# Three small attentions: stages moved within the period, and one signal split in two

## What was changed

Offsets move: in dca the copy of the normed input from -12 to -11, and a stage "squares" (squares on ScalarE, their sums on VectorE) leaves "heads" and goes to -9, one slot ahead; in causal input copy, projection, copy of queries and keys and padding one slot later, the copy in one instruction instead of two; in rope the addition and its statistics one slot earlier. Each kind gets a list of its own for the order within a slot. Padded queries and padded keys are signalled apart, and the turning waits only for its own. The causal value product no longer waits for the tanh of the same period; instead the product that feeds the tanh waits for the values to be read.

```diff
             if seg:
-                OFF.update(copy_x=-12, project=-9, heads=-8, rstd=-8, pads=-6, turn_av=3 * NS + 1, attended=3 * NS + 1,
+                OFF.update(copy_x=-11, project=-9, squares=-9, heads=-8, rstd=-8, pads=-6, turn_av=3 * NS + 1, attended=3 * NS + 1,
                            turn_out=4 * NS, out=4 * NS + 1, add=4 * NS + 2)
             elif causal:
-                OFF.update(copy_x=-12, project=-10, heads=-9, pads=-7, turn_av=3 * NS + 1, attended=3 * NS + 1,
+                OFF.update(copy_x=-11, project=-9, heads=-8, pads=-6, turn_av=3 * NS + 1, attended=3 * NS + 1,
                            turn_out=4 * NS, out=4 * NS + 1, add=4 * NS + 2, mod=4 * NS + 3)
             else:
                 OFF.update(copy_x=-16, project=-13, heads=-12, pads=-7, turn_av=2 * NS + 2, attended=2 * NS + 2,
-                           turn_out=2 * NS + 5, out=2 * NS + 6, add=2 * NS + 7, stats=2 * NS + 7)
+                           turn_out=2 * NS + 5, out=2 * NS + 6, add=2 * NS + 6, stats=2 * NS + 6)
...
-                STAGES = [("attended", NG), ("add", 1), ("turn_max", 2), ("score", NS), ("turn_av", NG), ("rstd", 2 * seg),
-                          ("copy_x", 1), ("score_t", NS), ("av", NS), ("pad_max", 1), ("turn", 4), ("turn_out", 1), ("out", 1), ("mod", int(causal)),
-                          ("project", 1), ("value", 1), ("heads", 2), ("pads", 1 + seg), ("stats", int(kind == "rope"))]
+                TIMES = dict(score=NS, score_t=NS, av=NS, turn=4, turn_max=2, turn_av=NG, attended=NG, rstd=2, pads=1 + seg)
+                if seg:
+                    ORDER = ("score_t", "turn_max", "score", "turn_av", "attended", "rstd", "copy_x", "av", "add", "pad_max", "turn", "heads",
+                             "turn_out", "out", "project", "pads", "squares", "value")
+                elif causal:
+                    ORDER = ("score_t", "turn_max", "score", "turn_av", "attended", "copy_x", "av", "add", "pad_max", "turn", "heads",
+                             "turn_out", "out", "value", "project", "mod", "pads")
+                else:
+                    TIMES["heads"] = 2
+                    ORDER = ("turn_max", "score", "score_t", "av", "turn_av", "attended", "copy_x", "add", "pad_max", "turn", "heads",
+                             "turn_out", "out", "project", "value", "pads", "stats")
+                STAGES = [(name, TIMES.get(name, 1)) for name in ORDER]
...
                     def value(b, n, r):
 
                         before = OFF["add"] // NS + 1
                         if not (isinstance(b, int) and b < before):
                             pe.wait_ge(x_done.sem, x_done.at(b - before, 1))
-                            if causal:
-                                pe.wait_ge(qT_sb.sem, qT_sb.at(b - before, 1))
+                        if causal and not (isinstance(b, int) and b <= before):
+                            pe.wait_ge(qT_sb.sem, qT_sb.at(b - before - 1, 1))
...
                     def turn(b, n, r):
 
-                        if n == 0:
-                            pe.wait_ge(qk_pad.sem, qk_pad.at(b, 1))
+                        if n % 2 == 0:
+                            pe.wait_ge(qk_pad.sem, qk_pad.at(b, n // 2 + 1))
...
                     def mod(b, n, r):
 
                         pe.wait_ge(x_done.sem, x_done.at(b, 1))
+                        later = (OFF["mod"] - OFF["value"]) // NS
+                        if not isinstance(b, int) or b + later < BATCH:
+                            pe.wait_ge(v_sb.sem, v_sb.at(b + later, 1))
...
                         elif causal:
-                            if n < 2:
-                                ch.link(dve.tensor_copy(fresh[:, n, :], PS[6][:, n * DIM:(n + 1) * DIM]))
-                                if n == 1:
-                                    dve.sem_inc(qk_read.sem, 1)
-                        else:
-
-                            if n == 0:
-                                dve.wait_ge(sq_done.sem, sq_done.at(b, 1))
...
+                            ch.link(dve.tensor_copy(fresh[:, :, :].rearrange("p a n -> p (a n)"), PS[6][:, :]))
+                            dve.sem_inc(qk_read.sem, 1)
+
+                    def squares(b, n, r):
+                        dve.wait_ge(sq_done.sem, sq_done.at(b, 1))
+                        sums = hsum[:, :, :].rearrange("p a h -> p (a h)")
+                        chain[0].link(dve.tensor_reduce(sums, prod[:, :, :].rearrange("p a (h e) -> p (a h) e", e=HD), AX, ALU.add))
+                        dve.tensor_scalar(hvar[:, :, :].rearrange("p a h -> p (a h)"), sums, 1.0 / HD, 1e-6,
+                                          ALU.mult, ALU.add).then_inc(rstd_in.sem, 1)
 
                     def pads(b, n, r):
...
-                        split_slots(ch, 0, r)
-                        split_slots(ch, 1, r)
-                        ch.settle()
-                        dve.sem_inc(qk_pad.sem, 1)
+                        for part in range(2):
+                            split_slots(ch, part, r)
+                            ch.settle()
+                            dve.sem_inc(qk_pad.sem, 1)
...
                 def _(act):
...
-                    def heads(b, n, r):
-                        if n:
-                            return
+                    def squares(b, n, r):
                         act.wait_ge(qk_ps.sem, qk_ps.at(b, 1))
                         if not (isinstance(b, int) and b == 0):
                             act.wait_ge(rstd_in.sem, rstd_in.at(b - 1, 1))
                         act.activation(prod[:, :, :].rearrange("p a n -> p (a n)"), PS[6][:, :], ACT.Square).then_inc(sq_done.sem, 1)
+
+                    def heads(b, n, r):
                         if not (isinstance(b, int) and b == 0):
-                            act.wait_ge(qk_pad.sem, qk_pad.at(b - 1, 1))
+                            act.wait_ge(qk_pad.sem, qk_pad.at(b - 1, 2))
                         act.copy(fresh[:, :, :].rearrange("p a n -> p (a n)"), PS[6][:, :]).then_inc(qk_read.sem, 1)
```

More of the change, by code:

```diff
@@ L455, in small_attention @@
             if seg:
-                OFF.update(copy_x=-12, project=-9, heads=-8, rstd=-8, pads=-6, turn_av=3 * NS + 1, attended=3 * NS + 1,
+                OFF.update(copy_x=-11, project=-9, squares=-9, heads=-8, rstd=-8, pads=-6, turn_av=3 * NS + 1, attended=3 * NS + 1,
                            turn_out=4 * NS, out=4 * NS + 1, add=4 * NS + 2)
             elif causal:
-                OFF.update(copy_x=-12, project=-10, heads=-9, pads=-7, turn_av=3 * NS + 1, attended=3 * NS + 1,
+                OFF.update(copy_x=-12, project=-9, heads=-8, pads=-6, turn_av=3 * NS + 1, attended=3 * NS + 1,
                            turn_out=4 * NS, out=4 * NS + 1, add=4 * NS + 2, mod=4 * NS + 3)
@@ L470, in small_attention @@
             AVT = PS[5] if NS == 8 else PS[6]
-            begin(BATCH, copied=1, ctx_loaded=0 if causal else 16 * len(segs), qk_ps=1, qk_read=1, v_ps=1, qk_pad=1, qkT_ps=4,
+            begin(BATCH, copied=1, ctx_loaded=0 if causal else 16 * len(segs), qk_ps=1, qk_read=1, v_ps=1, qk_pad=2, qkT_ps=4,
                   qkT_sb=4, v_sb=1, s_ps=NS, s_max=NS, m_pad=1, mT_ps=2, mT_sb=2, st_ps=NS, p_exp=NS, av_ps=NS,
@@ L608, in stats @@
                         ln_rstd(pool, ln_var.at(b, 1), b, 1)
-                    stages = dict(copy_x=copy_x, stats=stats)
+                    stages = dict(copy_x=copy_x)
                     if seg:
                         stages["rstd"] = head_rstd
+                    if kind == "rope":
+                        stages["stats"] = stats
                     run(pool, stages)
@@ L1062, in end_of_period @@
                         chain[0].close()
-                    run(dve, dict(score=score, pad_max=pad_max, heads=heads, pads=pads, attended=attended, add=add, stats=stats), start_of_period, end_of_period)
+                    stages = dict(score=score, pad_max=pad_max, pads=pads, attended=attended, add=add)
+                    if seg:
+                        stages["squares"] = squares
+                    else:
+                        stages["heads"] = heads
+                    if kind == "rope":
+                        stages["stats"] = stats
+                    run(dve, stages, start_of_period, end_of_period)
                 @block.scalar
@@ L1125, in _ @@
                     if seg:
-                        stages["heads"] = heads
+                        stages.update(squares=squares, heads=heads)
                     run(act, stages)
```

## The program it belongs to

```python
x = x + tanh(g_xattn[0]) * L0_xattn(layernorm(x), ctx, pos, ...)   # 32 heads of 8, rotary: "rope"
x = x + tanh(g_ffn[0]) * L0_ffn(layernorm(x), ...)
x = x + tanh(g_xattn[1]) * L1_xattn(layernorm(x), ctx, ...)
x = x + tanh(g_ffn[1]) * L1_ffn(layernorm(x), ...)                 # attention of 16 heads of 16: "causal"
x = x + tanh(g_xattn[2]) * L2_xattn(layernorm(x), ctx, ...)
x = x + tanh(g_ffn[2]) * L2_ffn(layernorm(x), ...)
x = x + tanh(g_xattn[3]) * L3_xattn(layernorm(x), ctx, ...)        # 16 heads of 16, two softmaxes: "dca"
x = x + tanh(g_ffn[3]) * L3_ffn(layernorm(x), ...)

# the attention inside L1_ffn
scores = einsum('bqhd,bkhd->bhqk', q, k) / sqrt(HD)
probs = softmax(where(causal, scores, finfo.min))
attn = einsum('bhqk,bkhd->bqhd', probs, v).reshape(b, s, d) @ Wo.T
mod = MOD_SCALE * tanh(attn @ A)

# the attention of layer 3: the last 16 of 128 context tokens have weights and a softmax of their own
q, k, k_dca = _ln(x @ Wq + bq, ...), _ln(y_main @ Wk + bk, ...), _ln(y_dca @ Wk_dca + bk_dca, ...)
out = (_attn(q, k, v) + _attn(q, k_dca, v_dca)) @ Wo + bo
```

## Where the time went without the edit

| | before |
|---|---|
| median of 3 runs | 2731.23 us |
| profiled execution, its time / span | 2737.03 us / 2735.2 us |
| mean granted TensorE clock (1 is full) | 0.902 |
| TensorE busy | 2365.9 us (86%) |
| VectorE busy | 1648.4 us (60%) |
| ScalarE busy | 1111.5 us (41%) |
| GpSimd busy | 690.7 us (25%) |
| rope runs at about | 45 to 360 us |
| causal runs at about | 950 to 1165 us |
| dca runs at about | 1990 to 2295 us |
| clock in rope, 50 us each from 50 us on | 0.77 0.80 1.00 1.00 0.80 0.61 |
| clock in causal, 50 us each from 950 us on | 1.00 1.00 1.00 1.00 |
| clock in dca, 50 us each from 2000 us on | 0.68 0.79 0.91 0.85 0.86 0.84 |

### One profiled run, no edit

How to read it: one execution, slowest core, us unless ns; L and a number is a source line. 1 busy time by engine, 2 the same in 40 slices (tenths; PEclk the granted TensorE clock), 3 DMA queues, 4 the chain that set the end, 5 groups by cost and what they waited for, 6 DMA issues and landing times. The chain is left out here.

```text
span 2735.2 us, 46638 instructions
## 1 busy us (share of the span) xinstructions
PE 2365.9 (86%) x16022; PEld 1890.3 (69%) x16031; DVE 1648.4 (60%) x3862; ACT 1111.5 (41%) x2327; POOL 690.7 (25%) x622
## 2 busy tenths in 40 slices
PE   5999935699999499989799999969778897989998
PEld 3666623499999366668679889858656666856667
DVE  5677467666667644456678888846745654522227
ACT  2455412344444154522367777732134443112211
POOL 2001000132322100022355555422244422510014
PEclk7899656799999799999999999989968887899999
DMA  2000030110000100000200000000000004121112
GB/s 81 5 6 4 1 121 0 62 45 9 4 8 1 62 1 1 1 6 1 89 5 9 6 4 1 1 33 1 4 3 5 5 3 163 52 109 45 45 41 83
DMA packets 36585, 77.11 MB, mean 28 GB/s; under 512 B 8801, under 2 KB 29921, under 8 KB 33330
## 3 DMA queue, kind: packets, MB, share of 16 engines
q1 hardware_dynamic: 33330, 66.36, 6.8%
q0 software_dynamic: 3072, 8.39, 0.9%
HBM read 58.22 MB, written 16.52 MB: 27 GB/s over the span
## 5 line engine op out<-in xcount | busy, mean ns | idle before, releaser
L987 DVE TENSOR_REDUCE nmax<-PS 128x4 f32<-128x512 f32 (+1 forms) x320 | 168.9, 578 | 171.7 <-PE PS L735 165.7
L1102 ACT ACTIVATE pT<-PS 128x512 f32<-128x512 f32 x256 | 149.7, 600 | 109.2 <-PE PS L758 108.5
L233 POOL TENSOR_TENSOR LNR<-LNV,MHALF 128x4 f32<-128x4 f32 (+4 forms) x48 | 41.4, 862 | 488.9 <-DVE LNV L227 487.9
L2627 PE MATMUL PS<-EXP_routed,XT_routed 128*128 x312 | 143.4, 603 | 2.3 <-DVE XT_routed L2704 2.3
L779 PE MATMUL PS<-pT,vs 128*32 128x128 f32 (+1 forms) x2048 | 135.6, 308 | 0.4 <-ACT avT L1112 0.4
L2015 ACT ACTIVATE H<-PS 128x512 f32<-128x512 f32 x64 | 38.2, 597 | 231.4 <-PE PS L1946 231.4
L605 POOL TENSOR_TENSOR hrstd<-hvar,MHALF 128x16 f32<-128x16 f32 x32 | 93.0, 2907 | 153.0 <-DVE hvar L951 153.0
L416 PE MATMUL PS<-IDENT,xn 128*128 128x128 f32 x224 | 42.6, 374 | 93.2 <-DVE xn L358 49.6
L1234 POOL TENSOR_TENSOR WREG<-WREG,STAT 128x512 f32<-128x512 f32 x64 | 66.5, 1040 | 217.5 <-DVE STAT L1354 217.5
L1084 ACT CAST qT<-PS 128x512 fp32r<-128x512 f32 x96 | 56.2, 585 | 149.4 <-PE PS L694 149.4
L1946 PE MATMUL PS<-XHI,WHI 128*128 128x512 f32 x256 | 102.5, 400 | 12.1 <-POOL WLO L2024 11.7
(11 more groups left out here) (400 smaller groups left out, 7606.8 us busy)
## 6 DMA issues: line engine op xcount, KB each, us to landing
EXP_routed<-experts SPq DMA_DIRECT2D x8, 1536.0 KB, 11.1
WREG<-weights SPq DMA_DIRECT2D x4, 1536.0 KB, 8.2
rows_in<-ZERO SPq DMA_DIRECT2D x1, 4992.0 KB, 16.2
XG_routed<-rows_in SPq DMA_DIRECT2D x39, 128.0 KB, 2.0
rows_out<-Y_routed SPq DMA_DIRECT2D x39, 128.0 KB, 1.7
WREG<-weights SPq DMA_DIRECT2D x2, 2129.0 KB, 11.7
WREG<-weights SPq DMA_DIRECT2D x2, 2048.5 KB, 9.5
WREG<-wo SPq DMA_DIRECT2D x2, 2048.0 KB, 7.9
```

Of the source, the lines that this page charges most:

```text
L987: ins = dve.tensor_reduce(dst, S[:, :, lo:hi], AX, ALU.max, negate=True)
L1102: act.activation(pT[:, u % PB, :], PS[2 + u % 2][:, :], ACT.Exp, scale=float(HD) ** -0.5).then_inc(p_exp.sem, 1)
L2627: ins = pe.matmul(bank[:, :], XT[:, c % 3, k, :], EXP[:, bass.ds(off + (which * GU + k * UH), UH)], start=(k == 0), stop=(k == KD - 1))
```

## Measured

New time over old: 0.9731, so faster.

The changed kernel takes 2654.09 us (median of 4 runs, 2646.94 to 2660.23), the kernel before 2728.27 us in the same comparison: a ratio of 0.9731, with a 95% interval of 0.9688 to 0.9773, 74 us at the medians. The profiled execution has a span of 2645.2 us and a mean TensorE clock of 0.923, against 2735.2 us and 0.902. These two executions are 90 us apart, 16 us more than the medians, so differences between the two traces are somewhat too large.

A forecast was written before the change was run, and what follows sets the result against it. The prediction took TensorE to bound all three small attentions, with its waits and clock as the gain: 32 us (last attention) + 14 (first) + 8 (causal) = 54 us, so 2677 us, range 2640 to 2707 us.

The forecast's parts named there:

- TensorE sets the pace, and waits off it are the gain: All three small attentions: TensorE busy 46.80 of 50 us (causal), 44.38 (last); the change can win its waits and clock.
- In dca the waits are worth 24 us and the clock 8 us: Last attention: waits lose 27 us, of which 24 counted; some 8 us more from faster transposes at higher clock, together 32.
- The query turning stops waiting because queries are signalled before keys are padded: Last attention: most of the query turning's 8.0 us wait for the signal following both paddings should go.
- Transposed scores ahead hide both the cast and the copy: Last attention: with transposed scores ahead of both turnings, most of 6.5 us (copy) and 5.9 us (cast) should go.
- Rope loses 14 us of waits: First attention: waits of 6.8 us for the addition and 8.9 us for a copy get other work ahead; 14 us counted.
- Causal gains 8 us: Causal attention: 6.4 us of waits at the turned maxima, plus the value product no longer behind the tanh; 8 us counted.
- The danger: Last two attentions: earlier addition or sum of squares holds score maxima, new waits 2 us a batch, 2745 us; slower 0.04.

## Review

### Why the prediction was right, and where its steps missed

The forecast was 2677 us, in a range of 2640 to 2707 us; the kernel takes 2654.09 us against 2728.27 us. The direction is right, the gain is larger: 74 us where 54 were counted (32 in the attention of the last layer, dca, 14 in that of the first, rope, and 8 in the causal one).

The main cause is dca. In its old code, at full clock, TensorE waited three times in each batch: 9.0 us for the padded queries and keys, 6.9 us for ScalarE's copy of queries and keys, and 4.6 us for a cast, in ten batches, together 2.05 us a batch. After the change these waits are gone, and a batch follows the last one in 13.43 us instead of 15.36 us; if all 15 distances were like these, that would be 29 us. The stage itself shrank from 306.0, 291.8 and 292.3 us (three executions of the old code) to 256.6 us, by 35 to 49 us. The first two of the old ones, then the new one: stretch, length, busy us of TensorE, its weight loads, VectorE, ScalarE and GpSimd, then the granted clock and the DMA.

```profile
1985.30:2291.30 306.00, 260.46 (x1856) 198.98 (x1856) 169.15 (x512) 137.41 (x257) 107.82 (x62) 0.82 0.02 4
1976.15:2267.95 291.80, 242.27 (x1856) 186.27 (x1856) 168.63 (x512) 137.30 (x257) 107.94 (x62) 0.89 0.02 4
```

```profile
1946.20:2202.80 256.60, 228.48 (x1856) 177.37 (x1856) 171.09 (x512) 137.92 (x257) 109.94 (x62) 0.92 0.02 4
```

TensorE's idle time in the stage, length less busy time, fell by 17 to 21 us. Its busy time for the same 1856 matmuls fell by 14 to 32 us, and that goes with the clock: 0.92 after, 0.82 to 0.89 before. Which of the pieces raised the clock was not tried by itself.

Each of the three waits was ended by a piece of its own:

- **The squares one slot earlier.** With the squares put back beside the copy, and both behind the turned output, the kernel took 2685.02 us, the stage 287.8 us and a batch 15.04 us. TensorE waited for the copy again (0.57 us a batch), and for GpSimd's input copy (0.71 us), which the change had put behind two powers that start from the squares.
- **VectorE's maxima ahead of the attended values.** With attended values and addition ahead of the maxima, and one signal for both paddings, it took 2671.89 us, and a batch 14.02 us; the turning of the queries waited 0.9 us a batch again.
- **Transposed scores ahead of the turned maxima.** With these behind, a batch took 13.73 us and the wait for the cast was back (0.46 us); the kernel's time, 2653.72 us, is too coarse to show it.

At full clock these three cost 1.61, 0.66 (with one signal in both) and 0.30 us a batch, 2.57 us together, where the change gained 1.93 us; without the new wait of 0.71 us they come to 1.86 us. The later slot of the input copy in dca was not tried by itself.

Point by point:

- *TensorE sets the pace, and waits off it are the gain.* Right: it is busy 49.78 of 50 us in dca afterwards.
- *In dca the waits are worth 24 us and the clock 8 us.* Right in kind; the term of the clock is too small. The three waits stood at 14.1, 7.1 and 6.5 us in the first trace of the old stage, 27.7 us, and are gone but for 0.8 us, while GpSimd's input copy costs 7 us more at the start: 17 to 21 us of idle time less. The busy time, counted as 8 us, fell by 14 to 32 us. The prediction itself put the slower transposes at a tenth of TensorE's time, which is 26 of 260.46 us, and counted 8.
- *The query turning stops waiting because queries are signalled before keys are padded.* Wrong. With both paddings signalled together the kernel took 2661.07 us at a ratio of 0.9735 to the kernel before (0.9731 with the change as it is), and the wait did not return. What ended it is VectorE's order, which the prediction named only as a danger.
- *Transposed scores ahead hide both the cast and the copy.* Half right: the cast's wait, not the copy's. The squares ended that one.
- *Rope loses 14 us of waits.* Half right. The value product no longer waits for the addition, but the second turning of the value products, which waited 11.8 us for a copy in the stage, now waits 14.7 us for VectorE's attended values, and the turned maxima wait 3.8 us for a cast. The second turning needs the bank of the first, which VectorE has to empty. The first turning now stands behind the last value product of the batch, and VectorE takes the score maxima ahead of the attended values. In one batch of the trace the first turning starts at 150.78 us, two maxima then hold VectorE for 1.29 us, the attended values begin at 152.73 us, and the second turning starts at 153.45 us, after 1.07 us of waiting. This is read from the trace; no run undid these moves. At full clock a batch took 16.99 us before and mostly 16.50 us after, some 7 us in 15 distances; it took 16.26 us, 11 us in all, with one signal for both paddings. With the rope part of the change put alone into the kernel before, and one signal, the kernel took 2722.75 us against 2727.63 us, a ratio of 0.9958 (0.9931 to 0.9985), 5 to 11 us; there batches of 16.26 us at full clock alternated with batches of 17.9 us at 0.90.
- *Causal gains 8 us.* Right in kind, a little small: 245.4 us before, 233.6 us after. The wait for the cast was 7.1 us in the stage, and the value product's wait at the tanh and right beside it another 5.0 us. The causal input copy stays at its old offset, -12, in the kernel that ran; the diff above shows -11 there, which is wrong. No run held this part alone; but in the two runs with old causal code the stage was 243.3 and 245.4 us, and in four more with the new code 233.5 to 236.1 us.
- *The danger: work put earlier on VectorE holds the score maxima back, 2 us a batch in the last two attentions, 2745 us.* It did not come about there. (On the forecast of 2677 us these 64 us would give 2741 us.) In rope the reverse came: the maxima, put earlier, hold the attended values back.

A reading of the two traces fell as well. They show rope 31 us shorter at a clock of 0.91 instead of 0.81, and this looked like a gain of the new order by the clock. But the new rope code took 296.7, 296.2 and 309.6 us in three executions, at clocks of 0.91, 0.91 and 0.86, and with one signal for the paddings 314.0, 307.9 and 309.4 us at 0.83 to 0.85; the old one was traced once. A single trace cannot carry such a difference. Of the 31 us, 24 lie at the end of the stage, behind the last batch's copy of sine and cosine; before, then after:

```profile
285.10:357.70 72.60, 67.75 (x544) 44.92 (x543) 27.23 (x81) 30.46 (x57) 2.19 (x4) 0.62 0.00 1
```

```profile
277.90:326.90 49.00, 44.09 (x540) 30.16 (x538) 27.04 (x81) 29.49 (x57) 2.19 (x4) 1.00 0.01 2
```

In the other executions of the new order this end took 49.0 us once, at clock 1.00, and 64.0 to 68.5 us four times, at 0.64 to 0.71. The Trainium skill, page "TensorE: Matmul & The Clock Gate", Part 1, says that the watch on TensorE's activity runs freely, so that the same kernel meets it in another phase from run to run. The spread of these stages, 296.2 to 309.6 us for the same code, is in keeping with that, though no run shows the phase. What puts an execution into one or the other stays open. That the clock itself has a price is shown by a kernel with the old schedule and unused transposes in rope's waits: it did more work, took the same 16.99 us a batch at full clock, and needed 2711.94 us against 2727.63 us, a ratio of 0.9934 (0.9904 to 0.9964).

The parts add up loosely: 35 to 49 us in dca, 12 in causal, 5 to 11 in rope, together 52 to 72 of 74 us. How the rest is shared out stays open, as the clock moves single stages by as much.

### What to carry to other kernels

Where engines take their work in order, a wait on the pace-setting engine is best followed back to what stands ahead of its releaser in that engine's queue: here it was another engine's order of work, not the signal, that made a wait. Compare schedules by the distance of two batches in a stretch at full clock, and not by stage lengths, which moved by 13 us for the same code. But this distance leaves out what the clock takes: with the rope part alone it fell from 16.99 to 16.26 us, while the mean over ten distances was 17.08 us. And look after a move at what the moved stage itself releases: score maxima ahead of the attended values ended a wait in dca, while in rope the turned value products only changed what they wait for.

### What was not expected of the hardware

Once down, the clock can stay down with hardly a wait left. In the run with the rope part alone, TensorE worked through a stretch at full clock with short waits, and then through a long one at half clock almost without idle time:

```profile
257.50:287.50 30.00, 28.27 (x334) 19.98 (x332) 23.77 (x74) 18.70 (x36) 2.14 (x4) 1.00 0.02 4
288.50:335.00 46.50, 46.41 (x339) 31.21 (x339) 13.74 (x36) 18.68 (x35) 1.10 (x2) 0.50 0.00 1
```

A clock of 0.50 is the lower of its two levels, 1.2 GHz; TensorE was busy 46.41 of 46.50 us and stayed there.

The change also costs something at the start of dca: GpSimd's input copy now stands behind two powers, and TensorE waits for it 14.6 us there, in three waits, against 7.2 us before. TensorE's waits in the dca before, 1985 to 2292 us, and in the changed one, 1946 to 2205 us (what waited, for whom, us in total, times, longest):

```profile
PE PS L648 <- POOL xs L601: 7.2, 3, 5.8
```

```profile
PE PS L659 <- POOL xs L610: 14.6, 3, 9.1
```

In the first of them the powers run from 1952.17 to 1957.97 us, and the copy behind them starts at 1958.59 us.
